# Rotating the queries two tiles per instruction on GpSimd, beside five scatters a turn

## What was changed

The tables of cosines and sines hold each row twice, so that a product covers both halves of the rotated part in one run. `rotate` takes a range of tiles. Tiles 0 to 3 are rotated one at a time as before, tiles 4 and 5 as a pair ahead of the first scatter. The pairs from tile 6 on begin in turns 2, 4, 6, 8 and 10, with one instruction behind the second and one behind the fourth scatter of each of two turns. Turns 1 to 8 issue five scatters, the others four. ScalarE waits for the count of rotations that holds its tile.

```diff
@@ -57,7 +57,7 @@
     inv = np.exp(-np.log(np.float32(ROPE_BASE)) * (np.arange(0, 2 * ROT, 2).astype(np.float32) / np.float32(2 * ROT))).astype(np.float32)
     theta = (pos[:, None] * inv[None, :]).astype(np.float32)
     part = np.arange(P)
-    rows = lambda a: np.ascontiguousarray(a.reshape(TPB, P, ROT).transpose(1, 0, 2).reshape(P, TPB * ROT))
+    rows = lambda a: np.ascontiguousarray(np.repeat(a.reshape(TPB, P, 1, ROT), 2, 2).transpose(1, 0, 2, 3).reshape(P, TPB * 2 * ROT))
     f32 = {
         "ident": np.eye(P),
         "cos": rows(np.cos(theta)),
@@ -214,7 +214,7 @@
     wproj = ar.take(NC * NPROJ).rearrange("p (c n) -> p c n", c=NC)
     qrow = [ar.take(H * (SROWS + MROWS), bf16).rearrange("p (h n) -> p h n", h=H) for _ in range(2)]
     qtok = [r[:, :, 0:SROWS].rearrange("p h (c d) -> p h c d", d=HD) for r in qrow]
-    rope = [ar.take(H * 2 * ROT).rearrange("p (h i d) -> p h i d", h=H, i=2) for _ in range(2)]
+    rope = [ar.take(2 * H * 2 * ROT).rearrange("p (t h n) -> p t h n", t=2, h=H) for _ in range(2)]
     rest = ar.take(H * HD).rearrange("p (h d) -> p h d", d=HD)
     SCORES_AT = ar.o // D
     NQ = 3
@@ -324,7 +324,9 @@
     ROUTE = ((1, 1, 1), (1, 0, 1))
     route_at = lambda T: ROUTE[T] if T < len(ROUTE) else (0, 0, 2 - T % 2 if T < 12 else 1)
     EXPERT_ROW, EXPONENTS, BIAS_AT = 13, 4, 18
-    SCATTERED_AT = lambda T: 6 if T in (NT - 4, NT - 3) else 4
+    SCATTERED_AT = lambda T: 5 if 0 < T < 9 else 4
+    ROTATED_AT = {2: 6, 4: 8, 6: 10, 8: 12, 10: 14}
+    roped_with = lambda T: T + 1 if T < TPB else 3 + T // 2
 
     NORM = ((0,), (1,), (2,), (3,))
 
@@ -844,7 +846,7 @@
             if part == 0:
                 if T >= 2:
                     act.wait_ge(s["q_T"], 2 * (T - 2) + 2)
-                act.wait_ge(s["roped"], T + 1)
+                act.wait_ge(s["roped"], roped_with(T))
             else:
                 act.wait_ge(s["q_left"], 2 * T + 1)
             source = q if part == 0 else rest
@@ -1473,8 +1475,7 @@
             pool.wait_ge(s["kv_out"], b + 1)
             k = qk[:, ts, H, :]
             x1, x2 = k[:, :, 0:ROT], k[:, :, ROT:2 * ROT]
-            cs = k32["cos"].rearrange("p (t d) -> p t d", d=ROT)
-            sn = k32["sin"].rearrange("p (t d) -> p t d", d=ROT)
+            cs, sn = [k32[n].rearrange("p (t d) -> p t d", d=2 * ROT)[:, :, 0:ROT] for n in ("cos", "sin")]
             pool.tensor_tensor(krope[0], x1, cs, ALU.mult)
             pool.tensor_tensor(krope[1], x2, sn, ALU.mult)
             pool.tensor_tensor(krope[2], x1, sn, ALU.mult)
@@ -1491,21 +1492,22 @@
             prep(pool.tensor_tensor(krest[1], krest[0], parts[:, :, 1, :], ALU.subtract))
             pool.tensor_copy(parts[:, :, 2, :], krest[1]).then_inc(s["k_split"], 1)
 
-        def rotate(T):
-            t = T % TPB
-            pool.wait_ge(s["proj_q"], T + 1)
-            q = qk[:, T, 0:H, :]
-            x12 = q[:, :, 0:2 * ROT].rearrange("p h (i d) -> p h i d", i=2)
-            over = lambda v: v[:, t * ROT:(t + 1) * ROT].unsqueeze(1).unsqueeze(1).to_broadcast([P, H, 2, ROT])
-            if T:
-                pool.wait_ge(s["roped"], T)
-            pool.tensor_tensor(rope[0], x12, over(k32["cos"]), ALU.mult)
+        def rotate(lo, hi):
+            pool.wait_ge(s["proj_q"], hi)
+            x12 = qk[:, lo:hi, 0:H, 0:2 * ROT]
+            n, t = hi - lo, lo % TPB
+            over = lambda v: v[:, 2 * ROT * t:2 * ROT * (t + n)].rearrange("p (t d) -> p t d", t=n).unsqueeze(2).to_broadcast([P, n, H, 2 * ROT])
+            a, b = [r[:, 0:n] for r in rope]
+            first, second = slice(0, ROT), slice(ROT, 2 * ROT)
+            if lo:
+                pool.wait_ge(s["roped"], roped_with(lo - 1))
+            pool.tensor_tensor(a, x12, over(k32["cos"]), ALU.mult)
             yield
-            prep(pool.tensor_tensor(rope[1], x12, over(k32["sin"]), ALU.mult))
+            prep(pool.tensor_tensor(b, x12, over(k32["sin"]), ALU.mult))
             yield
-            pool.tensor_tensor(x12[:, :, 0], rope[0][:, :, 0], rope[1][:, :, 1], ALU.subtract)
+            pool.tensor_tensor(x12[:, :, :, first], a[:, :, :, first], b[:, :, :, second], ALU.subtract)
             yield
-            pool.tensor_tensor(x12[:, :, 1], rope[0][:, :, 1], rope[1][:, :, 0], ALU.add).then_inc(s["roped"], 1)
+            pool.tensor_tensor(x12[:, :, :, second], a[:, :, :, second], b[:, :, :, first], ALU.add).then_inc(s["roped"], 1)
             yield
 
         def scatter():
@@ -1566,22 +1568,24 @@
                 find_down(G + 1)
 
         pool.wait_ge(s["c32"], 16)
-        def rotate_whole(T):
-            for _ in rotate(T):
+        def rotate_whole(lo, hi):
+            for _ in rotate(lo, hi):
                 pass
 
-        rotate_whole(0)
+        rotate_whole(0, 1)
         prepare_k(0)
-        rotate_whole(1)
+        rotate_whole(1, 2)
         prepare_k(1)
         prepare_k(2)
-        rotate_whole(2)
-        rotate_whole(3)
+        rotate_whole(2, 3)
+        rotate_whole(3, 4)
         prepare_k(3)
-        slots = scatter()
+        rotate_whole(4, 6)
+        slots, pieces = scatter(), iter(())
         for T in range(NT):
 
-            pieces = rotate(T + TPB) if T < NT - TPB else iter(())
+            if T in ROTATED_AT:
+                pieces = rotate(ROTATED_AT[T], ROTATED_AT[T] + 2)
             for i in range(SCATTERED_AT(T)):
                 if T > 0:
                     if i < 2:
@@ -1591,7 +1595,8 @@
                     else:
                         pool.wait_ge(s["weighted"], QB * (T - 1) + min(i, 4) - 2)
                 next(slots, None)
-                next(pieces, None)
+                if i % 2:
+                    next(pieces, None)
         for _ in slots:
             pass
 
```

## The program it belongs to

```python
def apply_rope(x, dims, offset=0, base=ROPE_BASE):      # dims = 8 of a head's 16
    half = dims // 2
    ...
    x1 = x[..., :half]
    x2 = x[..., half:dims]
    rest = x[..., dims:]
    rx1 = x1 * cos - x2 * sin
    rx2 = x1 * sin + x2 * cos
    return jnp.concatenate([rx1, rx2, rest], axis=-1)
...
q = apply_rope(q, ROPE_DIMS)
k = apply_rope(k, ROPE_DIMS)
scores = jnp.einsum('bhqd,bkd->bhqk', q, k[:, 0]) * scale
...
routed = jnp.einsum('ne,nef,efd->nd', comb, g * u, wd)  # 4 of 64 experts per token
...
x = x + attention(xn) + ffn(xn)
```

## Baseline

| what | before |
| --- | --- |
| median of 3 runs | 362.5 us (361.05 to 362.54) |
| the profiled execution: time, span | 360.58 us, 359.2 us |
| TensorE (PE) busy | 334.5 us (93%) |
| VectorE (DVE) busy | 251.1 us (70%) |
| ScalarE (ACT) busy | 181.5 us (51%) |
| GpSimd (POOL) busy | 252.4 us (70%) |
| chain that ended last, by engine | PE 68%, DVE 19%, ACT 6%, issue 5%, DMA 1% |
| granted TensorE clock, mean | 0.996 |

### Profiler output for the unedited kernel

How to read it: one execution, slowest core, us unless ns; L and a number is a source line. 1 busy time by engine, 2 the same in 40 slices (tenths; PEclk the granted TensorE clock), 3 DMA queues, 4 the chain that set the end, 5 groups by cost and what they waited for, 6 DMA issues and landing times.

```text
span 359.2 us, 8656 instructions
## 1 busy us (share of the span) xinstructions
PE 334.5 (93%) x2710; PEld 248.4 (69%) x2711; DVE 251.1 (70%) x728; ACT 181.5 (51%) x344; POOL 252.4 (70%) x506
## 2 busy tenths in 40 slices
PE   6898589898999999999999999999999999999982
PEld 3786455565656656589999999999974556655572
DVE  4989688999999978455555554444576377667786
ACT  2694687777887884555555555555542101110100
POOL 6487488887778777235566667778784777777774
PEclk9999999999999999999999999999999999999998
DMA  8960245455676666799997863597965334443444
GB/s 247 221 171 3 89 135 165 149 157 179 171 223 169 220 179 184 220 236 274 337 294 246 259 205 133 183 278 245 340 220 176 105 115 134 129 133 117 131 135 127
DMA packets 73036, 66.81 MB, mean 186 GB/s; under 512 B 9053, under 2 KB 68701, under 8 KB 72993
## 3 DMA queue, kind: packets, MB, share of 16 engines
q1 hardware_dynamic: 66433, 49.30, 46.6%
q0 software_dynamic: 6144, 16.79, 15.1%
q10 hardware_dynamic: 416, 0.18, 0.3%
HBM read 36.78 MB, written 29.23 MB: 184 GB/s over the span
## 4 chain that ended last, share of the span: by engine, by line
PE 68%; DVE 19%; ACT 6%; issue 5%; DMA 1%; DVEq 0%; ACTq 0%
PE bank L665 17%; PE bank L604 15%; PE bank L690 10%; PE bank L624 7%; PE bank L639 5%; DVE xall L1102 4%; PE bank L418 3%; PE bank L555 2%; PE bank L530 2%; DVE xall L1339 2%; DVE xall L1096 1%; PE bank L487 1%; ACT xall L860 1%; ACT xall L868 1%; ACT xall L851 1%
## 5 line engine op out<-in xcount | busy, mean ns | idle before, releaser
L1518 POOL DMA_INDIRECT xs_d<-spare,slot_i x64 | 64.3, 1005 | 23.4 <-issue 7.3
L1610 POOL DMA_INDIRECT wall<-y_d,y_row x64 | 62.8, 982 | 24.4 <-issue 18.9
L665 PE MATMUL bank<-xall,spare 128*128 x508 | 63.9, 279 | 0.0
L1293 DVE TENSOR_TENSOR spare<-bank,spare 64x512 f32<-64x512 f32 (+1 forms) x64 | 44.1, 689 | 28.1 <-ACT spare L909 27.2
L1545 POOL COPY spare<-wall 128x256 f32 x127 | 49.9, 416 | 17.1 <-PE bank L665 9.5
L665 PEld LDWEIGHTS bank<-xall,spare 128*128 128x128 f32 x508 | 59.4, 192 | 2.1
L604 PE MATMUL bank<-xnT,xall 128*128 128x512 f32 x128 | 57.3, 594 | 0.0
L922 ACT ACTIVATE spare<-bank 128x512 f32<-128x512 f32 (+1 forms) x62 | 33.7, 593 | 27.8 <-PE bank L690 16.6
L860 ACT ACTIVATE xall<-bank 98x1024 bf16<-98x1024 bf16 x32 | 32.9, 1027 | 19.0 <-PE bank L437 19.0
L604 PEld LDWEIGHTS bank<-xnT,xall 128*128 128x128 f32 x128 | 24.1, 190 | 25.1 <-issue 24.3
L885 ACT ACTIVATE xall<-bank 128x512 f32<-128x512 f32 x16 | 9.5, 597 | 59.6 <-PE bank L604 59.6
(11 more groups left out here) (174 smaller groups left out, 629.7 us busy)
## 6 DMA issues: line engine op xcount, KB each, us to landing
y_d<-spare SPq DMA_DIRECT2D x31, 512.0 KB, 4.0
wall<-in_wg SPq DMA_DIRECT2D x16, 256.0 KB, 3.6
wall<-in_wu SPq DMA_DIRECT2D x16, 256.0 KB, 4.8
wdn<-in_wd SPq DMA_DIRECT2D x16, 256.0 KB, 4.6
spare<-xs_d SPq DMA_DIRECT2D x32, 128.0 KB, 3.4
small<-xs_d SPq DMA_DIRECT2D x32, 128.0 KB, 3.5
wall<-in_x SPq DMA_DIRECT2D x4, 512.0 KB, 5.5
base_d<-spare SPq DMA_DIRECT2D x16, 128.0 KB, 3.7
```

The lines of the kernel that those rows point to most:

```text
L665: ins = pe.matmul(up_bank_of(G)[:, j * P:(j + 1) * P], wcur[i % NW][:, c * 2 * F:(c + 1) * 2 * F], x_half[c][:, bass.ds(o, P)], start=c == ...
L1293: ins = dve.tensor_tensor(hT[G % 2][half, 0:n], up_bank_of(G)[F:P, 0:n], sg[0:F, 0:n], ALU.mult)
L1518: pool.indirect_dma_start(out=xs_d, out_offset=bass.IndirectOffsetOnAxis(ap=slot_i[:, T, k:k + 1], axis=0), in_=x_n[b][:, t, :], in_offset ...
L1610: pool.indirect_dma_start(out=yk[:, T, k, :], out_offset=None, in_=of, in_offset=bass.IndirectOffsetOnAxis(ap=y_row[:, T, k:k + 1], axis=0 ...
```

## Forecast, written ahead of the run

VectorE and TensorE were taken to hold each other in the attention turns, with GpSimd a side worker. Plus 1 us for late pairs, less a gain of at most about 0.5 us, gave plus 0.5 us: 362.9 us, range 360.6 to 365.6.

## On the chip

Change in run time: +0.94%.

The changed kernel takes 365.76 us (median of 10 runs, 364.42 to 366.94) against 362.5 us before (10 runs, 360.38 to 363.72). The ratio is 1.0094, with a 95% interval of 1.0069 to 1.0119: slower by about 0.9%.

The account below looks back on a forecast made before the run.

Parts of the forecast that it names:

- Direction and first wait: Turn 4: tile 6 late for ScalarE's cast, moving the stacking by 0.8 us and VectorE's subtraction by 0.3 us.
- The ready time: GpSimd's rotation of tiles 6 and 7: ready at 65.7 us, 5.9 us after turn 3 starts at 59.8.
- About half of it once or twice more: Later pairs: about half of the first pair's 0.3 to 0.8 us, once or twice more; plus 1 us in all.
- The gain: GpSimd: some 9 us less work, tiles 4 and 5 ahead of the first scatter, scatters ending earlier; at most about 0.5 us.
- The end of the scatters: GpSimd's last scatter would end in turn 13, near 134 us, where it ended at 143.4 us.
- The strongest way to slower: GpSimd at 8 us per turn paces turns 2 to 9: 366.5 us; slower by over 0.5% had chance 0.26.

Follow-up runs that it names:

- five scatters alone: The kernel before with five scatters in turns 1 to 8 and nothing else changed, one tile still rotated per instruction; 361.8 us, ratio 0.9989.

## Review

### Why the prediction was wrong: the lateness was found, its size was not

**The main cause.** Each pair of rotated tiles was ready too late for ScalarE's cast of its first tile. In the changed kernel the casts waited 8.9 us for it in all (0.0 before), in turns 4, 6, 8, 10 and 12, and the twelve turns from the division of the attention result in turn 2 to that in turn 14 took 89.95 us instead of 86.49. With the same instructions and each pair begun one turn earlier, the turns took 86.51 us and the kernel 361.95 us, a ratio to before of 1.0001 (0.9971 to 1.0032) where the change has 1.0094 and 365.76 us. With the pairs in their late place but the casts reading an already rotated tile, the ratio was 0.9976 (0.9959 to 0.9994). The other way round, the kernel before with its single tiles rotated one turn later, nothing doubled and nothing denser, took 367.07 us (1.0125). What stays open is a part that the clock may have: the mean granted clock of the changed kernel's executions was 0.982 to 0.988, save the profiled one with 0.993, and that of the kernel before, timed beside the experiments, 0.986 to 0.998 with a median of 0.991. A clock lower by 0.005 over 364 us is an estimated 1.8 us of TensorE's time; whether it belongs to the late tiles, no trace here shows.

**Direction and first wait: right.** The prediction said that the pair for turn 4 would come too late and push the stacking and the subtraction behind it. It did, with a wait of 2.88 us at the cast.

**The ready time: too early by 1.6 us.** It was put at 65.7 us and was 67.29 us. The whole run stood 0.85 us later at the first scatter (41.64 against 40.79 us). Of the rest about 0.4 us is the size of the doubled instruction: a product of 256 elements was estimated at 0.57 us from the step between a 64-element sum and a 128-element product, and took 0.74 us; the sums took 0.46 instead of 0.41 us. That step compared two different shapes, and was too flat for more elements. Two scatters of turn 3 also took 1.21 and 1.31 us instead of 0.96. The Trainium skill, page GPSIMD Engine Reference, section 3.1, states about 2.6 cycles per element for such an operation at 1.2 GHz; from that figure, 128 more elements would be an estimated 0.28 us on top of the measured 0.41, and 0.69 us is nearer to the trace.

**"About half of it once or twice more": the step that failed.** The prediction counted 0.3 to 0.8 us for the first late pair and about half of that once or twice more, 1 us in all, against a schedule that has moved by then. All four later pairs were late too, with waits of 1.89, 1.13, 1.64 and 1.30 us, and the turns lost 3.46 us. By its own numbers the decay was too quick: a pair 3 us late (65.7 against 62.7 us) that moves the schedule by 0.8 us leaves the next one more than 2 us late. And GpSimd did not catch up. In the run whose casts read tile 5, where nothing waits for the pairs, they were ready 2.9 to 3.4 us behind the cast that wanted them, all five, with GpSimd at work without a break and taking as long for two turns as the loop did (15.29 and 15.29 us the first time). A pair that is always about 3 us late is waited for until the loop has slipped by about as much, which fits the 3.46 us; this last step is a reading of these numbers, and no run tests it alone.

Two things can keep a pair late. With the fifth scatter taken back GpSimd had time to spare, but the last piece of a pair stands behind the fourth scatter of its turn, which waits for TensorE's weighted product late in the turn, and the cast wants the tile at the head of the next: GpSimd waited for that product ahead of three of the five last pieces (0.34 to 0.64 us), and the casts still waited 7.1 us (364.08 us, ratio 1.0037). In the changed kernel that scatter waited beyond the usual gap only once (0.55 us, in turn 7); there the length of GpSimd's own queue is enough. With the pieces behind the first and third scatter instead of the second and fourth, the waits were 5.6 us and the kernel took 363.47 us (ratio 1.003).

**What the prediction did not have: lateness turned into contention.** It priced a late tile by the idle time that it passes on. In the changed kernel VectorE's busy time in these turns grew by 3.26 us, nearly the whole 3.46. ScalarE's cast starts when GpSimd's rotation ends, and that sets VectorE at a fixed distance behind GpSimd: in turns 4, 6 and 8 VectorE's small cast came 3.17, 3.18 and 3.36 us behind the end of the rotation, and ran into the second scatter and the doubled product of the next pair each time, for 0.47 to 0.65 us instead of 0.17. When the casts did not have to wait, as they read tile 5, GpSimd's product of turn 6 was at the same time (86.23 against 86.28 us), VectorE's small cast was at 83.99 instead of 85.75 us, and VectorE's busy time was 77.39 us, below the 78.17 us of before. So the meetings are a consequence of the lateness here, and not of the doubled instructions by themselves. How the 3.46 us divide between idle passed on and meetings can't be read off: the kernel before with single tiles a turn later lost 3.42 us in the same turns with no such growth (1.23 us of it in a turn at a granted clock of 0.81), and the run with the pieces behind the first and third scatter had the highest busy time of all (82.10 us) and lost only 2.41 us.

**The gain: right in kind.** The pair of tiles 4 and 5 did fit ahead of the first scatter (the wait there shrank from 5.62 to 3.26 us), but not for nothing: from 36 to 41 us VectorE was busy for 4.77 instead of 3.68 us, and the first scatter began at 41.40 to 41.64 us in the five kernels that rotate this pair there, at 40.79 to 41.13 in the three that do not. Some 9 us less work for GpSimd were forecast; the estimated durations give 1.0 us for each of six pairs, 6 us, and GpSimd's busy time fell by 3.2 us (252.4 to 249.2). The end of the scatters was put near 134 us and was 140.16, as the late turns held GpSimd back; where nothing was late it came at 137.12 us with pairs a turn earlier and 136.95 us with the casts reading tile 5. The 3 us that are left are the first scatter, 0.6 to 0.8 us later, and five pairs with 0.44 us more each than estimated (2.40 against 1.96 us). The gain of at most 0.5 us was 0.70 us: the stretch from the division of the attention result in turn 14 to the last one took 17.61 us instead of 18.31 in every run whose scatters ended early, with five scatters alone too (17.62), and 18.32 us where the fifth scatter was taken back.

**The strongest way to slower** was put at 366.5 us, with an instruction twice as dear and a loss of 0.8 to 1 us in every second turn. The loss came in this form, with an instruction 1.8 times as dear (0.74 over 0.41 us), and belonged into the likeliest case; GpSimd needed 7.65 us a turn where nothing waited for it (15.29 us for two), not far from the 8 us there. The forecast of 362.9 us was near no change; the 365.76 us lie 0.16 us above the range.

### What to carry to other kernels

When work of a side engine is merged into larger pieces, the price to compute first is the time at which the last piece is ready against the time at which its reader wants it, with every wait that stands in the queue ahead of that piece. A side engine that has no time to spare in a round does not catch up: here its pieces stayed 2.9 to 3.4 us late in all five rounds. And where it has time to spare, a wait in its queue that is tied to the reader's own schedule can still keep the piece late, as with four scatters a turn. If the reader can be given one more round of lead, as here by starting each pair one turn earlier, the lateness costs nothing to remove; and when an engine's busy time grows for unchanged instructions, look whether a new wait has brought it into step with the engine that shares its access to SBUF.

### What the hardware showed that was not expected

- A small VectorE instruction next to GpSimd can cost three to four times its own time: 0.64 us for a cast of 16 elements that takes 0.17 us alone. It goes both ways: a GpSimd product of 256 elements, 0.73 us when alone, took 1.74 us in the changed kernel beside a VectorE product of 1,024 elements, which itself took 1.64 instead of 1.23 us. The Trainium skill, page SBUF — State Buffer, section Who interferes with whom, has one side block for the whole of the other's instruction; the small cast agrees with that, while in the second case both were longer than alone. The second case in the changed kernel, then the same two apart, with the casts reading tile 5:

```profile
89.09 1.64 DVE L1254 TENSOR_TENSOR wdn<-wdn 128x1024 f32<-128x1024 f32 x1
89.56 1.74 POOL L1506 TENSOR_TENSOR xall<-xall,cf 128x256 f32<-128x256 f32 x1
```

```profile
87.29 1.23 DVE L1254 TENSOR_TENSOR wdn<-wdn 128x1024 f32<-128x1024 f32 x1
89.41 0.74 POOL L1506 TENSOR_TENSOR xall<-xall,cf 128x256 f32<-128x256 f32 x1
```

- The granted clock of TensorE was at the lower of its two levels (0.50, 1.2 of 2.4 GHz) for some microseconds, from about 40 to 49 us, in some profiled runs (changed, five scatters alone, pairs a turn earlier) and not in others (before, pairs with four scatters a turn). One microsecond of it before, changed, and with five scatters alone:

```profile
42.00:43.00 1.00, 0.33 (x9) 0.19 (x6) 0.23 (x1) 1.00 (x3) 0.82 (x2) 1.00 0.83 265
```

```profile
42.00:43.00 1.00, 1.00 (x4) 0.73 (x4) 0.39 (x1) 0.00 (x0) 0.82 (x1) 0.50 1.11 333
```

```profile
42.00:43.00 1.00, 1.00 (x6) 0.69 (x5) 0.00 (x0) 0.00 (x1) 0.80 (x3) 0.50 1.07 333
```

  The last of these has the same instructions as the kernel before up to the fifth scatter of turn 1, which comes later than this fall of the clock, and reached the division of turn 2 at 52.95 us against 51.16 before and 53.05 changed. So most of the 1.89 us that the changed kernel's profile had lost ahead of turn 2 is what one profiled run differs from another, and no part of the explanation. About half a microsecond may be the change's own: the changed kernel with four scatters a turn, at a granted clock of 1.00 up to there like before, reached that division at 51.69 us.
